# Loading a tile of x by four DMAs with rows of 2 KB instead of one DMA with rows of 8 KB

### What is the reference?

```python
v_i = feature_emb[:, idx_i, :]            # feature_emb: 4096 x 32 x 64
v_j = feature_emb[:, idx_j, :]
proj = jnp.einsum('bpe,pfe->bpf', v_i, W) # W: 496 x 64 x 64
return proj * v_j                         # 4096 x 496 x 64
```

### What was edited?

x of a tile is loaded by four DMAs that are issued one after the other on the same queue. Each brings eight fields, that is 128 rows of 2 KB. The semaphore of the buffer rises by 16 for each, so the readers wait for four times the count; they wait for all four parts, as before for the one.

```diff
+X_PARTS = 4
+X_PART_COLS = FIELDS // X_PARTS * EMBED
...
         def x_landings(t, buffer):
-            return (t - buffer) * 8 + 16
+            return ((t - buffer) * 8 + 16) * X_PARTS
...
-            def load_x(t, buffer):
-                act.dma_start(x_rows[:, buffer, :], x[bass.ds(t * P, P), :]).then_inc(x_landed[buffer], 16)
+            def load_x(t, buffer, part):
+                fields = slice(part * X_PART_COLS, (part + 1) * X_PART_COLS)
+                act.dma_start(x_rows[:, buffer, fields], x[bass.ds(t * P, P), fields]).then_inc(x_landed[buffer], 16)
...
-                    load_x(t + 1, 1 - buffer)
+                    for part in range(X_PARTS):
+                        load_x(t + 1, 1 - buffer, part)
...
-            load_x(0, 0)
+            for part in range(X_PARTS):
+                load_x(0, 0, part)
```

### What does the profiler show before the change?

The page is one execution under the profiler, slowest core; times in us unless marked ns, Lnnn a source line. Parts: engine busy times, 40 slices in busy tenths (PEclk is TensorE's granted clock), DMA queues, the critical chain, the costliest instruction groups (busy, mean ns, idle before and its releaser), DMA issues.

```text
span 1344.6 us, 16055 instructions
## 1 busy us (share of the span) xinstructions
PE 1277.1 (95%) x5504; PEld 659.0 (49%) x5504; DVE 1179.4 (88%) x1504; ACT 66.8 (5%) x65; POOL 0.7 (0%) x6
## 2 busy tenths in 40 slices
PE   7999999999999999999999999999999999999994
PEld 3555454454445454554554554544455445554452
DVE  5999898998989989899898998998988989989895
ACT  0000000000000000000000000000000000000000
POOL 0000000000000000000000000000000000000000
PEclk9999999999999999999999999999999999999997
DMA  9999999999999999999999999999999999999998
GB/s 397 419 428 431 426 432 429 416 433 425 421 420 419 418 431 424 427 403 411 427 420 416 415 416 431 418 419 424 421 409 429 414 422 415 404 432 425 412 396 348
DMA packets 39177, 562.18 MB, mean 418 GB/s; under 512 B 4480, under 2 KB 4864, under 8 KB 10496
## 3 DMA queue, kind: packets, MB, share of 16 engines
q1 hardware_dynamic: 34560, 528.50, 93.7%
q10 hardware_dynamic: 4608, 33.56, 5.9%
HBM read 41.94 MB, written 520.09 MB: 418 GB/s over the span
## 4 chain that ended last, share of the span: by engine, by line
PE 42%; DMA 39%; DVE 12%; issue 5%; DVEq 0%; SPq 0%; ACT 0%
DMA out<-stage 38%; PE slot L252 23%; PE slot L260 17%; DVE stage L298 12%; PE slot L217 3%; DMA x_rows<-x 1%; SPq L170 0%; DVEq L289 0%; ACT x_turned L195 0%; DVEq L136 0%; DVEq L107 0%
## 5 line engine op out<-in xcount | busy, mean ns | idle before, releaser
L298 DVE TENSOR_TENSOR stage<-slot,x_rows 128x512 f32<-128x512 f32 (+15 forms) x1504 | 1179.4, 852 | 149.9 <-PE slot L252 98.8
L252 PE MATMUL slot<-w,x_turned 64*128 64x512 f32 (+5 forms) x2624 | 1086.6, 540 | 40.5 <-DVE stage L298 39.0
L260 PE MATMUL slot<-w,x_turned 64*128 64x512 f32 (+3 forms) x2368 | 976.2, 542 | 0.8
L260 PEld LDWEIGHTS slot<-w,x_turned 64*128 64x128 f32 x2368 | 398.8, 190 | 418.7 <-DVE stage L298 261.4
L252 PEld LDWEIGHTS slot<-w,x_turned 64*128 64x128 f32 x2624 | 418.8, 188 | 217.1 <-DVE stage L298 180.7
L195 ACT ACTIVATE x_turned<-slot 128x1024 f32<-128x1024 f32 x64 | 65.5, 1023 | 1235.0 <-PE slot L217 1235.0
L217 PE MATMUL slot<-identity,x_rows 128*128 128x128 f32 x512 | 70.8, 282 | 8.4 <-DMA x_rows<-x 8.4
L217 PEld LDWEIGHTS slot<-identity,x_rows 128*128 128x128 f32 x512 | 55.5, 142 | 31.7 <-DVE stage L298 18.9
L195 ACT ACT_TABLE_LOAD x1 | 1.3, 1283 | 1.2 <-PEq L319 1.2
L184 POOL TENSOR_SCALAR_AFFINE_SELECT identity<-identity 128x128 f32<-128x128 f32 x1 | 0.3, 293 | 0.2 <-POOL identity L182 0.2
L182 POOL MEMSET identity<- 128x128 f32 x1 | 0.2, 205 | 0.3 <-POOLq L319 0.3
## 6 DMA issues: line engine op xcount, KB each, us to landing
out<-stage SPq DMA_DIRECT2D x32, 3776.0 KB, 18.5
out<-stage SPq DMA_DIRECT2D x32, 3264.0 KB, 18.6
out<-stage SPq DMA_DIRECT2D x32, 2752.0 KB, 16.8
out<-stage SPq DMA_DIRECT2D x32, 2240.0 KB, 19.0
out<-stage SPq DMA_DIRECT2D x32, 1728.0 KB, 18.0
out<-stage SPq DMA_DIRECT2D x32, 1216.0 KB, 17.1
x_rows<-x ACTq DMA_DIRECT2D x32, 1024.0 KB, 11.9
out<-stage SPq DMA_DIRECT2D x32, 896.0 KB, 17.8
```

What stands on the lines that cost most here:

```text
L252: done = nc.tensor.matmul(even_slot[:, col:col + cols], x_turned[0:EMBED, i // 2, :], w[0:EMBED, wcol:wcol + cols], start=True, stop=True)
L260: done = nc.tensor.matmul(odd_slot[:, col:col + cols], x_turned[EMBED:P, i // 2, :], w[EMBED:P, wcol:wcol + cols], start=True, stop=True)
L298: done = nc.vector.tensor_tensor(stage_of(k)[:, a:a + n], slot[:, col:col + n], x_rows[:, buffer, j * EMBED:j * EMBED + n], MULT)
```

### How long did it take before?

| what | value |
|---|---|
| time, median of 3 runs | 1346.9 us (1346.71 to 1346.98) |
| profiled execution: its time | 1346.46 us |
| profiled execution: its span | 1344.6 us |
| PE busy | 1277.1 us (95%) |
| DVE busy | 1179.4 us (88%) |
| ACT busy | 66.8 us (5%) |
| HBM read, written | 41.94 MB, 520.09 MB |
| first transpose starts | 8.36 us |
| store DMAs, issue to landing | 16.8 to 19.0 us |

### Faster or slower?

Change in run time: +0.81%.

The change takes 1357.6 us (median of four runs, 1357.26 to 1358.28) against 1346.8 us for the kernel before in the same session: a ratio of 1.0081, 95% interval 1.0069 to 1.0094, or 10.8 us slower. The profiled execution's span is 1355.2 us.

A forecast was written before the change was run, and what follows sets the result against it. The prediction took the DMA engines to bound the kernel. To 1346.9 us it added 4 us for engines lacking work at the start and 1 us for extra packets, giving 1352 us, range 1346 to 1359.

The forecast's parts named there:

- DMA engines bound the kernel: Whole span: the DMA engines are 9 tenths or more busy in nearly every slice, moving 418 GB/s; PE and DVE wait inside that.
- The queues take turns packet by packet: Loads of x beside stores or w: queues alternate by packet, fitting x's 11.9 us where 1 MB at half rate needs 5.
- With 2 KB rows x would then take some 25 us: Steady state: x, alternating in 2 KB rows with larger store rows, comes some 25 us after issue instead of 11.9.
- The later, slower x stays hidden: Steady state: x's next reader turns it about 33 us after the issue, so some 25 us of loading costs nothing.
- The start costs about 4 us: Start: x comes late beside w, loads keep engines busy to about 27 us, then they lack work for some 4 us.
- The first store was forecast 5 us late: Start: x whole after 11 us instead of about 5.5, so everything up to the first store moves by about 5 us.
- So the cost per packet is small; I estimate +1 us in all: Each tile's 384 extra data and 48 completion packets: +1 us in all, as both queues cost 0.176 and 0.177% per MB.

### Why was the prediction right in direction and range, and too low by half?

The main cause: rows of 2 KB cost time on the DMA engines, which are the kernel's limit, in two places. At the start x gets a smaller share of the engines beside w and comes late, so that the engines run out of work before the first store; and every later load takes more engine time. With only the first x in four parts the kernel took 1351.4 us (4.7 us more than before), with only the later x in four parts 1353.6 us (6.9 more); the whole change costs 10.8. Short packets carry most of it: with 2 KB packets in a single DMA per tile the kernel took 1354.0 us (7.2 more), with four DMAs of 8 KB rows 1349.4 us (2.6 more).

| version | first transpose, us | MB moved by 44 us | engine time per MB of x, us | time, us |
|---|---|---|---|---|
| before | 8.36 | 17.69 | 37.6 | 1346.8 |
| the change | 16.02 | 15.92 | 45.5 | 1357.6 |
| only the first x in four parts | 15.95 | 15.61 | 38.1 | 1351.4 |
| only the later x in four parts | 8.78 | 17.16 | 46.1 | 1353.6 |
| the change, w only after the first x | 6.43 | 15.96 | 46.8 | 1356.9 |
| 2 KB packets in one DMA | 14.76 | 16.16 | 41.6 | 1354.0 |
| four DMAs, every fourth row of 8 KB | 10.95 | 17.66 | 38.4 | 1349.4 |
| four DMAs, 32 neighbouring rows of 8 KB | 14.77 | 14.37 | 44.2 | 1366.2 |

(Engine time per MB, of one engine: the share of x's queue from 210 to 1260 us, times 1050 us, times 16 engines, over its MB there.)

- **DMA engines bound the kernel: right.** They are full in nearly every slice, and the time followed the bytes not moved. With only the first x split, 2.08 MB were missing at 44 us, 5.0 us at 418 GB/s, and 4.7 us were lost at the end. TensorE, busy for 95% of the span, is not the limit: with w held back until x had landed, its first multiplication began as early as before (11.39 us, before 11.41) and the kernel was still 10.2 us slower.
- **The queues take turns packet by packet: right.** In the kernel before the change the records from 3 to 7 us sort into 16 sequences, one for each engine, and in every one a row of w and a row of x follow each other in turn; with 2 KB packets in one DMA, 300 packets of w and 300 of x came between 6 and 12 us. The Trainium skill (DMA: Bandwidth & Descriptors, "Queues, rings and completion order") states that an engine drains a whole packet, typically 9 to 17 descriptors, of one queue before it goes to the next. Here the turns are of single rows, and the measurement decides.
- **"With 2 KB rows x would then take some 25 us": right in number, in part by luck.** In the change the last row of a tile's x ended 25.0 us after the first issue, but fifteen sixteenths of its rows had ended after 10.4 us (medians of 32 tiles). In the tile issued at 636.8 us most engines ran out of store rows after some eight turns and moved the rest of x one row behind another; only on the last one did the turns go on to 662 us.
- **The later, slower x stays hidden: right.** TensorE waited for x once, at the start; what the later loads cost is engine time, not a wait for x.
- **The start costs about 4 us: right in size, in part by luck.** With only the first x split, 4.7 us were lost. The first store was forecast 5 us late and came 7.3 us late. The turns alone make x 6.4 us late: that is the delay with 2 KB packets in one DMA (14.76 us against 8.36), where the engines moved 383 GB/s from 2 to 8 us, no less than before (379). In the change they moved 301 GB/s there, a loss that the forecast did not have. Of the 1.77 MB that the change lacks at 44 us, 0.47 belong to these 6 us; the engines were without work for a little over 2 us, not for 4. With w held back until x had landed, the first store went out as early as before (23.83 us) and the kernel still took 1356.9 us: the loss is the bytes not moved by then, not the late store.
- **"So the cost per packet is small; I estimate +1 us in all": this step failed.** With only the later x split, 6.9 us were lost. The forecast compared two queues whose packets of 8 KB and about twice as much cost the same per MB, and carried that on to 2 KB; there a MB took 45.5 us of one engine's time instead of 37.6. The records show what the comparison hid: a row of 2 KB took 84 ns, one of 8 KB 309 ns, a completion of 4 B 9 ns (medians, 210 to 1260 us). The 225 ns for 6 KB more are 75 ns for 2 KB, so some 9 ns are left for each row, as much as a completion takes; that is 3% of an 8 KB row and 11% of a 2 KB row. The Trainium skill (DMA: Bandwidth & Descriptors, "Specifications") gives 512 B as the least transfer for line rate; here 2 KB rows already cost more than 8 KB rows, and the measurement decides.

The direction was forecast and the time lies in the range; but a range from 1346 to 1359 us held no loss at all as well as one of 12 us, so that says little for the sum.

What the dearer x costs in the end is only in part settled. Over the whole span x's queue took 96 us of all engines instead of 79 (7.1% of 1355.2 us, 5.9% of 1344.6), 17 us more, but the queue of w and the stores took 1251 instead of 1260 (92.3% and 93.7%), 9 us less. The 8 us that remain and the time without work make the 10.6 us between the spans. Why store rows became cheaper beside short rows of x was not tried.

The part of the four DMAs is open too. Their extra completions are too small for it: 48 a tile at 9 ns are 0.9 us over 32 tiles and 16 engines, an estimate from the medians above. But 2 KB rows took 92.5 ns on the mean in the change and 85.2 in a single DMA, which is why a MB there took 41.6 us; no run shows what slows those rows. With 8 KB rows four DMAs hardly changed x's engine time (38.4 us for a MB), and yet the kernel lost 2.6 us.

### What carries over to other kernels?

Where the DMA engines are the limit, ask of a change how many bytes they will have moved by a given time, not when one transfer lands: bringing the first x in early by holding back the others gained 0.7 us of 10.8. Queues that take turns row by row share the bytes in proportion to row length (x with 2 KB rows had 0.61 of 2.48 MB beside w), so a load that must land early beside long rows is better off with long rows: in one DMA, x was there at 8.36 us with rows of 8 KB and at 14.76 us with rows of 2 KB. A cost per packet is only known for the sizes that the profile has.

### What did the hardware show that was not expected?

- Four DMAs of 32 neighbouring rows took 1366.2 us, the same four DMAs with every fourth row 1349.4 us. Packets, bytes and completions are equal; only which rows, and so which partitions, a DMA has differs. From 2 to 8 us the engines moved 267 GB/s with neighbouring rows and 386 with spread ones, at about the same busy share (0.94 and 0.96).
- Where the rows of a DMA are spread over all partitions, the low rate of the first microseconds came only with short rows and four DMAs at once. From 2 to 8 us the engines moved 383 GB/s with 2 KB rows in one DMA, 386 with four DMAs of every fourth row of 8 KB, and 301 with four DMAs of 2 KB rows, at busy shares of 0.94 to 0.97. The cause stays open.
- Issuing became slower: before, one issue of x took 0.37 us (median of 32); after, 1.14 us (median of 128). ACT is busy for 5% of the span, so it had the time; whether a later issue made x later, no run separates.
